# Flamingo block on one core: K stacked SBUF to SBUF, Q scratch in long rows, prologue and stage orders rewritten

## The diff under test

K no longer passes through DRAM: in every batch its parts are moved within SBUF in eight transfers, four for the low part and four for the high part, each of which writes its rows twice (`move_k`). The stacked rows take another order (low first, then high in pairs), and `QS`, `QD` and the head order in `VA` and `WO` follow it; the Q scratch keeps both chunks of a row beside each other. The clearing of pads and tiles, the first loads and the splits of the weights become words of the lists; W1 and W2 are loaded and split in eight parts through `HG`, the low parts on GpSimd. The lists of the steady state and of batches -3 to 5 and 32 are new.

```diff
 RING = 4
 VW = DH + 1
 HR = 3
-W2_PART = 2
-DIRECT = 2
+W_PART = 512
 
...
 ORDER = [stages(text) for text in (
-    """dn.0+2 s.11+1 st.4+1 s.12+1 st.5+1 wo+1 st.6+1 s.13+1 k.0 x2n+2 st.7+1 s.14+1 lo.0 st.8+1 ql+1 kl+1
-       dh.1+2 s.15+1 k.1 lo.1 st.9+1 s.0 lo.2 x2t s.1 xn dn.1+2 st.10+1 s.2 st.11+1 rt pv.0+1 pv.1+1 rx mt
-       rw.0 lo.3 pv.2+1 pv.3+1 s.3 up.0 s.4 lo.4 up.1 lo.5 s.5 ct rw.1 up.2 rw.2 rw.3 rw.4 s.6 up.3 ks xl
-       lo.6 rw.5 s.7 up.4 s.8 au+1 up.5 s.9 up.6 s.10 n1 up.7 s.11 st.0 s.12 m lo.7 v.2+1 s.13 xt v.0 st.1
-       s.14 cl+1 v.1 st.2 s.15 st.3 v.2 st.4 kl s.0-1 ct-1 st.5 s.1-1 q.0 s.2-1 st.6 st.7 q.1 s.3-1 n2 st.8
-       ol+1 pv.0""",
-    """mt s.4 st.9+1 wo+1 rw.6+1 st.10+1 qs+1 s.5 st.11+1 rw.7+1 s.6 k.0 k.1 m pv.1+1 pv.2+1 pv.3+1 au+1 s.7
-       st.0 s.8 v.0 s.9 xb st.1 n1 v.1 st.2 dh.0+1 n2 cl+1 s.10 ks l1-1 st.3""")]
+    """st.5+1 dh.0+2 s.11+1 n2+1 dn.0+2 st.6+1 wo+1 x2n+2 st.7+1 s.12+1 st.8+1 dh.1+2 st.9+1 dn.1+2 kd.0+1
+       x2t s.13+1 st.10+1 s.14+1 kd.1+1 ql+1 k.0 k.1 s.15+1 st.11+1 lo.0 rt pv.0+1 pv.1+1 xn rx rw.0 rw.1
+       pv.2+1 mt cl+1 pv.3+1 rw.2 rw.3 s.0 up.0 m s.1 up.1 s.2 up.2 lo.1 s.3 au+1 up.3 s.4 up.4 lo.2 s.5
+       kd.0 up.5 s.6 lo.3 lo.4 up.6 s.7 xl n1 ct s.8 up.7 s.9 v.2+1 ct-1 st.0 s.10 st.1 kd.1 s.11 rw.4 v.0
+       s.12 lo.5 xt s.13 v.1 cl st.2 s.14 st.3 v.2 lo.6 rw.5 st.4 s.15 ol+1 rw.6 q.0 st.5 s.0-1 st.6 q.1""",
+    """mt st.7+1 s.1 st.8+1 s.2 k.0 st.9+1 st.10+1 s.3 k.1 st.11+1 pv.0+1 pv.1+1 pv.2+1 l1-1 pv.3+1 m s.4
+       au+1 rw.7+1 s.5 st.0 v.0 n2+1 s.6 st.1 s.7 v.1 st.2 st.3 s.8 s.9 n1 wo+1 st.4 s.10 qs+1 lo.7+1 xb+2""")]
 
 
 SPECIAL = {k: stages(text) for k, text in (
     (-3, """"""),
-    (-2, """cl+1 xl-2 l1 xn cx ct wk k.0 wv k.1 wq xt ka.2 l1-2 kd.1 q.0 q.1 qs v.0 cl v.1 xn-2 tg v.2 v.0-1
-       v.1-1 kd.0 ct-1"""),
-    (-1, """k.0 k.1 xt-1 v.2"""),
-    (0, """s.0 s.1 s.2 s.3 s.4 ql+1 kd.1+1 s.5 kd.0+1 s.6 s.7 ka.2+1 s.8 lw2.0 s.9 s.10 s.11 lw1 q.0 on+1 s.12
-       s.13 ct q.1 s.14 s.15 k.0"""),
-    (1, """mt k.1+1 v.0+1 cl+2 s.0 s.1 w2.0 qs+1 s.2 m s.3 w1 st.0 ks+1 s.4 s.5 st.1 cl+1 kl+1 k.0 k.1 s.6 st.2
-       s.7 st.3 v.1+1 st.4 s.8 s.9 ql st.5 st.6 ks l1-1 on+1 ct st.7 s.10 pv.0 s.11 xn-1 st.8 st.9 pv.1
-       st.10 lw2.1 s.12 v.2+1 s.13 s.14 st.11 v.0 pv.2 s.15 v.1 s.0-1 s.1-1"""),
-    (2, """mt v.2+1 s.2 s.3 au+1 m pv.3+1 s.4 s.5 s.6 kl+1 k.0 st.0 s.7 cl+1 s.8 st.1 w2.1 k.1 s.9 ct st.2 s.10
-       v.0 st.3 v.1 n1 lw2.2 pv.0 st.4 s.11 v.2 s.12 st.5 s.13 xt st.6 st.7 xl s.14 st.8 ks wl m-1 st.9 n2
-       s.15 q.0 on+1 pv.1 s.0-1 cl bo s.1-1 xb+3 w2.2 lw2.3 pv.2 qs"""),
-    (3, """mt s.2 q.1+1 k.0 st.10+1 s.3 st.11+1 k.1 ks s.4 pv.3+1 s.5 v.0 kl+1 au+1 s.6 st.0 st.1 s.7 ql on+1 n1
-       wr st.2 st.3 s.8 st.4 wo+1 s.9 n2 m-1 s.10 st.5 wo ct w2.3 x2n+1 st.6 s.11 cl s.12 ks-1 pv.0 pv.1
-       st.7 st.8 k.0-1 pv.2 x2t-1 s.13 st.9 s.14 lo.0-1 st.10 k.1-1 st.11 s.15 up.0-1 pv.3 rt-1 lo.1-1
-       up.1-1"""),
-    (4, """mt up.2 up.3 au+1 xl lo.2 l1 up.4 up.5 xn v.1+1 s.0 s.1 xb+3 xb+1 st.0 kl+1 v.2+1 lo.3 st.1 s.2 st.2
-       s.3 v.0 s.4 lo.4 st.3 rx kl s.5 st.4 n1 s.6 cl rw.0 up.6 s.7 rw.1 up.7 ct s.8 rw.2 lo.5 n2 s.9 v.1
-       m-1 st.5 rw.3 s.10 s.11 lo.6 xt v.2 s.12 s.13 k.0-1 rw.4 rw.5 st.6 wo pv.0 rw.6 s.14 st.7 lo.7 s.15
-       q.0 q.1 s.0-1 pv.1 rw.7"""),
-    (5, """mt st.8+1 s.1 k.1 s.2 st.9+1 s.3 st.10+1 dh.0+1 qs+1 st.11+1 s.4 pv.2+1 pv.3+1 l1-1 au+1 xb ks s.5
-       s.6 v.0 n1 s.7 st.0 s.8 st.1 v.1 st.2 n2 st.3 s.9 s.10 ct"""),
-    (32, """m s.11+1 st.4+1 wo+1 st.5+1 s.12+1 st.6+1 pv.0+1 pv.1+1 st.7+1 x2n+2 dn.0+2 x2t st.8+1 st.9+1 dh.1+2
-       up.0 s.13+1 st.10+1 st.11+1 rt lo.0 s.14+1 rx s.15+1 up.1 dn.1+2 ol+1 mt pv.2+1 pv.3+1 up.2 rw.0 rw.1
-       up.3 up.4 ol-1 lo.1 ol-3 lo.2 rw.2 up.5 au+1 up.6 st.0 st.1 n1 dh.0 st.2 rw.3 st.3 rw.4 lo.3 st.4
-       st.5 n2 rw.5 st.6 pv.0 st.7 st.8 rw.6 pv.1 st.9 pv.2 st.10 rw.7 st.11 wo lo.4"""),
+    (-2, """zp zq zr ld.3 zi wk ld.2 zh cx wq l1 xn tg ld.1 wv k.0 k.1 xt ct v.0 bo ka.0 ld.0 l1-2 q.0 ld.5 q.1
+       xn-2 xt-2 ld.4 ld.6 v.1 w.0 v.2"""),
+    (-1, """k.0 l1-3 ct v.0 wl xn-3 lw.0 k.1 q.0-1"""),
+    (0, """s.0 s.1 cl+3 q.1 s.2 zy v.1+1 s.3 s.4 s.5 on+1 s.6 v.2+1 s.7 s.8 k.0 s.9 s.10 k.1 s.11 ld.7 qs+2 v.0
+       s.12 ct xl s.13 v.1 w.1 s.14 s.15 kd.1+2 ql+1 v.2 cl+2 s.0-1"""),
+    (1, """mt zo s.1 s.2 kd.0+2 v.0 zv s.3 s.4 v.1 kd.1+2 ct s.5 xt-1 s.6 st.0 xb+2 on+1 st.1 s.7 cl+2 wr k.0
+       st.2 s.8 qs+1 lw.1 s.9 st.3 k.1 st.4 kd.0+1 s.10 q.0-1 cl+1 st.5 s.11 m q.1-1 s.12 st.6 w.2 lw.2 pv.0
+       ct-1 s.13 st.7 s.14 st.8 s.15 v.2"""),
+    (2, """mt pv.1+1 on+1 s.0 s.1 pv.2+1 s.2 s.3 st.9+1 st.10+1 s.4 s.5 kd.1+2 ql+1 st.11+1 s.6 cl+1 st.0 s.7
+       st.1 s.8 st.2 s.9 pv.3+1 w.3 au+1 s.10 s.11 st.3 v.0 s.12 st.4 s.13 v.1 st.5 s.14 st.6 s.15 k.0 w.4
+       s.0-1"""),
+    (3, """mt kd.1+2 s.1 m+1 st.7+1 k.1+1 lw.3 st.8+1 v.2+1 st.9+1 kd.0+2 s.2 s.3 n1+1 xl+1 pv.0+1 st.10+1
+       st.11+1 s.4 pv.1+1 w.5 st.0 st.1 s.5 s.6 pv.2+1 pv.3+1 n2+1 ct au+1 lw.4 st.2 s.7 s.8 k.0 st.3 st.4
+       cl+1 on+1 n1 k.1 st.5 w.6 s.9 s.10 st.6 pv.0 qs+1 wo+1 s.11 n2 m lw.5 v.0 wo st.7 s.12 st.8 pv.1 s.13
+       st.9 x2n+1 v.1 s.14 kd.0+1 s.15 st.10 kd.1+1 lw.6 v.2 st.11 x2t-1 s.0-1 pv.2 pv.3 w.7"""),
+    (4, """mt lo.0 l1 s.1 up.0 s.2 up.1 rt lo.1 lo.2 ql+1 s.3 up.2 au+1 s.4 up.3 lo.3 up.4 s.5 s.6 k.0 lo.4 k.1
+       s.7 s.8 lw.7 kd.0+1 n1 up.5 up.6 ct s.9 up.7 kd.1+1 s.10 v.0 st.0 xn s.11 st.1 n2 s.12 v.1 st.2 lo.5
+       s.13 rx st.3 s.14 xt xb+3 st.4 xl pv.0 m s.15 st.5 st.6 s.0-1 q.0 q.1 lo.6"""),
+    (5, """mt cl+2 st.7+1 s.1 st.8+1 k.0 s.2 rw.0+1 lo.7+1 st.9+1 st.10+1 rw.1+1 l1-1 rw.2+1 rw.3+1 k.1 s.3 ct
+       st.11+1 kd.0+1 kd.1+1 cl+1 pv.1+1 pv.2+1 pv.3+1 s.4 au+1 v.2+1 s.5 st.0 st.1 s.6 v.0 m s.7 st.2 s.8
+       st.3 rw.4+1 wo+1 st.4 qs+1 n1 rw.5+1 rw.6+1 s.9 xb+2 v.1 rw.7+1 s.10"""),
+    (32, """dh.0+2 n2+1 m s.11+1 wo+1 st.5+1 s.12+1 st.6+1 pv.0+1 pv.1+1 st.7+1 x2n+2 dn.0+2 x2t st.8+1 st.9+1
+       dh.1+2 up.0 s.13+1 st.10+1 st.11+1 rt lo.0 s.14+1 rx s.15+1 up.1 dn.1+2 ol+1 mt pv.2+1 pv.3+1 up.2
+       rw.0 rw.1 up.3 up.4 ol-1 lo.1 ol-3 lo.2 rw.2 up.5 au+1 up.6 st.0 st.1 n1 dh.0 st.2 rw.3 st.3 rw.4
+       lo.3 st.4 st.5 n2 rw.5 st.6 pv.0 st.7 st.8 rw.6 pv.1 st.9 pv.2 st.10 rw.7 st.11 wo lo.4"""),
     (33, """au+1 lo.5+1 pv.3+1 lo.6+1 n1 lo.7+1 up.7+1 n2 wo x2n+1 dh.1+1 dn.0+1"""),
...
-        QS = sb("QS", [128, NH, RING * SQ], F32R)
-        KHI = sb("KHI", [128, DC, SK], F32R)
-        KLO = sb("KLO", [128, DC, SK], F32R)
+        QS = sb("QS", [128, 2, 2, NPAIR, TOK], F32R)
+        KHI = sb("KHI", [128, DC, SKP], F32R)
+        KLO = sb("KLO", [128, DC, SKP], F32R)
...
 
-        KD = nc.dram_tensor("k_parts", (2, 2, NPAIR, 32, SK), F32, kind="Internal").ap()
-        QD = nc.dram_tensor("q_parts", (2, 2, DC, 4, DH, TOK), F32, kind="Internal").ap()
+        QD = nc.dram_tensor("q_parts", (2, 2, 64, DC * TOK), F32, kind="Internal").ap()
...
-        W1_IN, WK_IN, WV_IN, WQ_IN = raw(0, DC, FF), raw(DC * FF, DC, D), raw(DC * (FF + D), DC, D), raw(DC * (FF + 2 * D), DC, D)
-        W2_IN = HG[:, :, :].rearrange("p r n -> p (r n)")[:, 0:W2_PART * D].rearrange("p (c n) -> p c n", c=W2_PART)
-
-        def w2_part(i):
-
-            return slice(W2_PART * i, min(W2_PART * (i + 1), FC))
-
-        def loads_of(b):
-            return 48 * ((b.k - DIRECT) // 2 + 1)
-
-        def move_k(engine, b, row):
-
-            part, moved = (KLO, klo_moved) if row == 1 else (KHI, khi_moved)
-            for p in range(4):
-                engine.dma_start(KS[32 * row:32 * row + 32, b.ring, p:NPAIR:4, 0:SK].bitcast(F32),
-                                 part[32 * p:32 * p + 32, :, :].bitcast(F32)).then_inc(moved[b.k], 16)
+        THIRD = NH * SQ
+        WK_IN, WV_IN, WQ_IN = raw(0, DC, D), raw(THIRD, DC, D), raw(2 * THIRD, DC, D)
+        W_IN = HG[:, :, :].rearrange("p r n -> p (r n)")[:, 0:W_PART]
+
+        def w_part(i):
+
+            if i < 4:
+                c, n = i % 2, slice(W_PART * (i // 2), W_PART * (i // 2 + 1))
+                return w1[c * 128:(c + 1) * 128, n], W_IN, W1[0][:, c, n], W1[1][:, c, n]
+            c = slice(2 * (i - 4), 2 * (i - 3))
+            return (w2[c.start * 128:c.stop * 128].rearrange("(c p) n -> p c n", p=128),
+                    W_IN.rearrange("p (c n) -> p c n", c=2), W2[0][:, c, :], W2[1][:, c, :])
+
+        def head(h):
+
+            return 2 * NPAIR // DC * (h // 2 % DC) + 2 * (h // 2 // DC) + h % 2
+
+        def move_k(engine, b, high):
+
+            for p in (0, 2, 1, 3):
+                slots = KS[32 if high else 0:96 if high else 32, b.ring, DC * p:DC * (p + 1), :]
+                part = (KHI if high else KLO)[32 * p:32 * p + 32, :, :].rearrange("p c n -> p (c n)").bitcast(F32)
+                if high:
+                    part = part.unsqueeze(1).to_broadcast([32, 2, DC * SKP])
+                engine.dma_start(slots.rearrange("p c n -> p (c n)").bitcast(F32),
```

(189 more changed lines are left out.)

86 lines of the change are left out of this document (44 added, 42 removed).

## What the kernel has to compute

```python
# x: (32, 112, 256) f32, ctx: (32, 375, 256) f32; 16 heads of 16
def xattn(q, k, v, wq, bq, wk, bk, wv, bv, wo, bo):
    qh, kh, vh = split_heads(q @ wq + bq), split_heads(k @ wk + bk), split_heads(v @ wv + bv)
    attn = softmax(einsum('bhqd,bhkd->bhqk', qh, kh) / sqrt(16))
    return merge_heads(einsum('bhqk,bhkd->bhqd', attn, vh)) @ wo + bo
def ffn(x, router_w, w1, b1, w2, b2):      # 256 -> 1024 -> 256
    p2 = top_2_of(softmax(x @ router_w)); p2 = p2 / sum(p2)
    return (gelu(x @ w1 + b1) @ w2 + b2) * sum(p2)
x = x + tanh(g_xattn[0]) * xattn(layernorm(x), ctx, ctx, ...)
x = x + tanh(g_ffn[0]) * ffn(layernorm(x), ...)
```

## Baseline

| | before |
|---|---|
| median of three runs | 735.21 us (734.54 to 737.82) |
| profiled execution: its time / its span | 734.14 us / 732.1 us |
| TensorE matmul busy | 696.4 us (95%) |
| VectorE / ScalarE / GpSimd busy | 514.4 (70%) / 402.5 (55%) / 321.3 us (44%) |
| mean granted TensorE clock | 0.991 of full speed |
| DMA moved | 103.21 MB in 84,021 packets, 141 GB/s |

### One profiled run, no edit

One profiled execution on the slowest core, in us unless ns is written; L12 is line 12 of the kernel. 1 busy time (PEld: TensorE's weight loads), 2 busy tenths in 40 slices (PEclk: granted clock), 3 DMA queues, 4 the chain that ended last, 5 costly groups with the idle time before them and its releaser, 6 DMA issues.

```text
span 732.1 us, 20618 instructions
## 1 busy us (share of the span) xinstructions
PE 696.4 (95%) x7648; PEld 652.3 (89%) x7648; DVE 514.4 (70%) x1298; ACT 402.5 (55%) x800; POOL 321.3 (44%) x476
## 2 busy tenths in 40 slices
PE   3688999999999999999999999999999999999987
PEld 2566888999999999999999999999999999988966
DVE  6378788777776777776777777777677777766422
ACT  2124666465564646556564746556474655656753
POOL 4313436444434545434344544343454543424246
PEclk9979999999999999999999999999999999999999
DMA  4868789866748585764658486684758576450000
GB/s 146 179 198 169 187 189 224 155 170 137 178 104 174 125 187 132 171 167 124 158 111 206 103 187 154 129 190 110 165 122 182 139 171 150 104 93 3 15 1 27
DMA packets 84021, 103.21 MB, mean 141 GB/s; under 512 B 9589, under 2 KB 79570, under 8 KB 83922
## 3 DMA queue, kind: packets, MB, share of 16 engines
q1 hardware_dynamic: 83282, 101.12, 59.9%
q10 hardware_dynamic: 640, 0.77, 0.5%
HBM read 65.05 MB, written 34.05 MB: 135 GB/s over the span
## 4 chain that ended last, share of the span: by engine, by line
PE 87%; DVE 4%; ACT 2%; issue 2%; POOL 2%; SPq 1%; DMA 1%; ACTq 0%; POOLq 0%; DVEq 0%
PE P L921 42%; PE S L951 13%; PE T L963 11%; PE OT L978 11%; PE P L1004 4%; PE TR L987 2%; PE TR L1060 1%; DVE NEGM L764 1%; PE TR L1043 1%; ACT PROBS L678 1%; PE TR L994 1%; PE TR L936 1%; DVE XN L832 1%; PE TR L1028 1%; DMA QS<-q_parts 1%
## 5 line engine op out<-in xcount | busy, mean ns | idle before, releaser
L764 DVE TENSOR_REDUCE NEGM<-S 112x1 f32<-112x375 f32 x512 | 267.3, 539 | 73.4 <-PE S L951 71.3
L678 ACT ACTIVATE PROBS<-T 125x448 f32<-125x448 f32 x384 | 196.2, 543 | 106.0 <-PE T L963 98.4
L951 PE MATMUL S<-KS,QS 96*112 96x376 f32 x512 | 181.7, 361 | 9.6 <-DVE NEGM L764 6.3
L963 PE MATMUL T<-QS,KS 98*125 98x224 f32 x768 | 150.6, 282 | 3.1 <-ACT PROBS L678 1.7
L963 PEld LDWEIGHTS T<-QS,KS 98*125 98x125 f32 x768 | 129.3, 188 | 10.0 <-ACT PROBS L678 4.6
L582 POOL CAST HT_HI<-HG 128x224 fp32r<-128x224 f32 x128 | 47.3, 369 | 152.0 <-ACT HG L701 144.0
L951 PEld LDWEIGHTS S<-KS,QS 96*112 96x112 f32 x512 | 91.3, 180 | 23.5 <-DVE NEGM L764 13.0
L566 POOL CAST CT_HI<-CTRAW 128x750 fp32r<-128x750 f32 x31 | 25.1, 810 | 161.7 <-DMA CTRAW<-in_ctxT 151.0
L584 POOL TENSOR_TENSOR HT_LO<-HG,HT_HI 128x224 fp32r<-128x224 f32 x128 | 85.2, 666 | 10.3
L978 PE MATMUL OT<-PROBS,VA 125*17 125x112 f32 x3072 | 87.6, 260 | 0.0
L701 ACT ACTIVATE HG<-P,B 128x224 f32<-128x224 f32 x128 | 57.2, 447 | 53.4 <-PE P L921 52.2
(11 more groups left out here) (113 smaller groups left out, 1496.8 us busy)
## 6 DMA issues: line engine op xcount, KB each, us to landing
KS<-k_parts SPq DMA_DIRECT2D x90, 375.0 KB, 7.1
CTRAW<-in_ctxT SPq DMA_DIRECT2D x32, 375.0 KB, 3.5
k_parts<-KHI SPq DMA_DIRECT2D x30, 375.0 KB, 3.9
k_parts<-KLO SPq DMA_DIRECT2D x30, 375.0 KB, 4.5
...
```

The costliest lines, as they stand in the source:

```text
L678: act.activation(PT[0:KN, k, pp * 4 * SQ:(pp + 1) * 4 * SQ], T_BANK[i % 2][0:KN, 0:4 * SQ], ACT.Exp, scale=SCALE).then_inc(exp_done, 1)
L764: dve.tensor_reduce(NEGM[:, b.par, i:i + 1], S_BANK[i % 2][0:SQ, 0:SK], AX.X, ALU.max, negate=True).then_inc(max_done, 1)
L951: pe.matmul(S_BANK[i % 2][0:SQ, 0:SKP], QS[0:96, i, b.ring * SQ:(b.ring + 1) * SQ], KS[0:96, b.ring, i // 2, :], start=True, stop=True).th ...
L963: mm = pe.matmul(T_BANK[i % 2][0:KN, r * 2 * SQ:(r + 1) * 2 * SQ], KS[0:98, prv.ring, pair, k * KN:(k + 1) * KN], QS[0:98, 2 * pair:2 * pa ...
```

## Expected

The prediction took TensorE to bound the kernel, busy without a visible gap from 300 to 400 us. Terms of 4 + 3 + 1 + 2 = 10 us took 735.2 to 725 us, range 716 to 735.

## Measured

Faster: a run takes 2.5% less time than it did.

The changed kernel takes 716.7 us (median of four runs, 716.08 to 718.17) against 734.9 us before: the ratio is 0.9747, with a 95% interval of 0.9717 to 0.9777. That is 18 us less. The profiled executions span 715.5 and 732.1 us.

A forecast was written before the change was run, and what follows sets the result against it.

The forecast's parts named there:

- K's detour through DRAM lies off the path: 0 us: Stretch from 300 to 400 us: removing K's detour shortens nothing, as K is made two batches ahead and no matmul is removed.
- The first projection 2 us earlier: Fill: with K's weights and context loaded first and clears split up, the first projection, at 10.4 us, starts 2 us earlier.
- The first scores a further 2 us earlier, 4 in all: Fill: Q in rows twice as long with less traffic beside it brings first scores a further 2 us, 4 in all.
- 3 us for the weights in small parts, half on GpSimd: Between 40 and 120 us: splitting W1 and W2 small, half on GpSimd, returns 3 of 7.7 us of gaps.
- 1 us for the clock: Fill: a shorter wait ahead of the scores leaves perhaps 1 us less of low clock.
- 2 us in the steady state: Steady state: the new order may close short gaps hidden under the pipelined ends; 2 us allowed.
- The tail: 0: End of the run: the tail keeps nearly its order, so 0 us is gained.
- The rival, that eight transfers clog the queue and TensorE waits 0.4 us a batch,: K or Q lands late in 28 batches (11 us); with 8 us saved in the fill, 738 us; slower given 0.09.

## Looking back

### Why the time fell by 18 us, and what of the prediction held

**What was forecast and what came.** The prediction was 725 us, 10 us less than before, with a range of 716 to 735; measured were 716.7 us, 18 us less (ratio 0.9747, 0.9717 to 0.9777), inside the range by 0.7 us. The place was right: the fill, and little in the steady state. The size of the fill was not: 8 us were forecast there and 16 came.

**The main cause** is the fill behind the first scores (34 us before, 29 us after) up to about 130 us: at equal work the changed kernel leads by 4.5 us at the first scores and by 16.1 us at 136 us. It comes from the new order of the work together with weight splits cut into eight small parts whose low halves GpSimd makes, and it needs K moved without DRAM. With the new K and Q transfers in place throughout, the four combinations took:

| new transfers, and ... | weights in large pieces, VectorE | weights in eighths, GpSimd |
|---|---|---|
| old order | 732.1 us | 755.0 us |
| new order | 727.3 us (723.4 with W1's split later) | 716.7 us |

The transfers alone give 2.4 us of the 18 (732.1 against 734.5 us measured beside it). The other 15.4 need both the order and the small parts; the small parts at old places cost 23 us, since their loads wait for splits and for other transfers in one queue, and ScalarE and GpSimd stand behind them. In the new order the transfers are worth more than 2.4 us: with K through DRAM from the third batch on it took 724.1 us, 7.4 us more. The order alone gives 4.8 us, or 8.7 us with the large split kept out of the wait for Q. The rest came only with the small parts. Part of it goes with TensorE's clock: with the large pieces the new order had 25 to 28 us at half clock instead of 7 to 14, at 0.31 us each (see the clock below) an estimate of 5 of the 10.6 us. Whether that is a cause or follows from the longer waits is not shown. Not separated within "the order" are its single words.

**Why the forecast of the fill was too small.** It counted the idle time of TensorE and the one wait for Q, and had no term for the new order of the fill beyond them. (The gaps from 40 to 120 us that it set out from are 6.9 us, TensorE being busy 73.1 of 80 us, and not 7.7.) But behind the first scores the work also goes at VectorE's pace while TensorE shows as busy: each of the 16 scores of a batch needs a maximum of 0.54 us, in two alternating banks. From 34.3 to 41.7 us the kernel before does 12 scores and nothing else on TensorE, which counts as busy for 6.3 of 7.4 us; VectorE is busy 5.3 us of them. The clock is at half there, and what share of the slow pace is the clock's is not shown. VectorE's groups in the first 60 us, first before, then with the new transfers alone, then in the changed kernel (busy us, mean ns, idle time before them):

```profile
L764 DVE TENSOR_REDUCE NEGM<-S 112x1 f32<-112x375 f32 x26 | 13.0, 540 | 4.8 <-PE S L951 4.8
...
L715 DVE MEMSET QS<- 128x3584 f32 x1 | 3.0, 3045 | 0.7 <-issue 0.7
L734 DVE TENSOR_TENSOR W_LO<-PROBS,W_HI 128x2048 fp32r<-128x2048 f32 x1 | 2.3, 2279 | 0.0
L734 DVE TENSOR_TENSOR WV_LO<-PROBS,WV_HI 128x512 fp32r<-128x512 f32 x1 | 1.8, 1844 | 0.0
```

```profile
L774 DVE TENSOR_REDUCE NEGM<-S 112x1 f32<-112x375 f32 x28 | 14.1, 541 | 5.2 <-PE S L955 5.2
```

```profile
L773 DVE TENSOR_REDUCE NEGM<-S 112x1 f32<-112x375 f32 x36 | 18.2, 537 | 0.9 <-PE S L954 0.7
...
L741 DVE MEMSET QS<- 128x1792 f32 x1 | 1.6, 1552 | 0.3 <-issue 0.3
```

26 maxima by 60 us before, 28 with the transfers alone, 36 after. Ten scores more are 0.6 of a batch, and at 20.9 us a batch that is 13 us. They fit in for two reasons. The splits of W1 and WV (2.3 and 1.8 us) have left VectorE; half of a clear has too, but it had also left it in the kernel with the transfers alone. And VectorE's idle time ahead of the maxima fell from 4.8 to 0.9 us: the new order has projections, scores and maxima side by side where the old one ran 12 scores with nothing else. From 29 to 49 us, the first 20 us behind the first scores, VectorE is busy 18.3 us; in the kernel before it was busy 14.5 us from 34 to 54 us. The new order without the small parts shows the two reasons apart: there the idle time is only 0.3 us, but 24 maxima are done by 60 us, and 32 with W1's split later (idle 0.2 us). Over the whole run VectorE is busy 500.9 us instead of 514.4, GpSimd 335.3 instead of 321.3. Putting only the low halves of the eight parts back on VectorE cost 7 us (723.8 us, two runs at 721 and two at 727, the latter with more time at half clock). Even the two at 721 us are 4 us above the changed kernel, so the engine itself matters.

**Point by point.**

- *K's detour through DRAM lies off the path: 0 us.* Right for the steady state: with K through DRAM again a pair of batches takes 41.56 us, as in the changed kernel (41.55), though 0.56 of the DMA time is used instead of 0.44. Wrong for the fill: that kernel took 724.1 us, 7.4 us more, with one 3.9 us wait for a K load and 3.4 us of half clock behind it. A transfer that has slack in the steady state had none while the first batches were under way. The new loads stood at places chosen for this run, so their cost at other places is open.
- *The first projection 2 us earlier.* It came 3.9 us earlier (6.5 us instead of 10.4), and it was worth almost nothing: with the old clears and load order put back the kernel took 717.6 us, 0.9 more. TensorE waited 6.4 us in one piece up to 21.2 us for the next pair's layernorm. VectorE's part of that was done at 17.3 us, but GpSimd, which makes the reciprocal root, was splitting the second context, whose load had landed at 15.4 us, and scaling a bias until 19.0 us.
- *The first scores a further 2 us earlier, 4 in all.* They started 5.3 us earlier; the lead at equal work was 4.5 us there. The size held, but not its parts: with the old clears and loads put back the first scores still started 4.2 us earlier, so the early first projection gave 1.1 us and the rest came behind it, where the changed kernel no longer waits for Q at all.
- *3 us for the weights in small parts, half on GpSimd.* This is the step that was mis-sized: taking it back cost 10.6 us, or 6.7 us with the large split at its old, later place. It is not a gain by itself either, as the same parts cost 23 us in the old order.
- *1 us for the clock.* The half-clock stretch of the fill went from 13.7 us (33.2 to 46.8 us, under the first scores) to 6.8 us (17.6 to 24.4 us, mostly under the wait for the layernorm). Over 27 runs of the kernel before, each further microsecond at half clock went with 0.31 us more time (the one with a mean clock of 0.991 took 731.8 us, those with 0.981 took 735 to 737). The two kernels differ by 13.4 us of it on average, which makes an estimate of 4 us. It is a correlation: in the kernel before with 42 additional matmuls ahead of the first scores TensorE still stood idle for 2.0 us before them and the clock still fell (738.0 us), so the clock's share was not isolated, and part of it may be a consequence of the order rather than a cause beside it.
- *2 us in the steady state.* About 3 us came: the lead grew from 16.1 us at 136 us to 19.4 us at 606 us. Every kernel in the new order ran at 41.56 us a pair of batches; in the old order it was 41.74 us with the new transfers and 41.78 us with the old ones. The order's 0.2 us a pair make some 2 us. The new transfers alone gained 1.2 us over the same stretch, as the kernel before also had a pair of 41.9 and one of 42.4 us. It is not K's detour: with K through DRAM in the new order the lead grew by 3.4 us all the same.
- *The tail: 0.* Nearly 3 us of lead were given back behind 606 us; a stretch of 3.4 us at half clock at 632 us lies there. The two other kernels in the new order that had such a stretch at 635 and 636 us gave back 2.8 and 2.7 us, the three that had none 1.1 to 1.2 us. So the stretch goes with some 1.6 us. What starts it was not tried.
- *The rival, that eight transfers clog the queue and TensorE waits 0.4 us a batch,* did not happen: TensorE has no idle time from 120 to 600 us. It is not an empty worry, though: in the old order with the small parts one weight load was issued 8.3 us after its buffer was free, behind K's and Q's transfers, and TensorE waited 10.1 us for what hung on it.
